# A new step order on every engine, landing semaphores by half, and the last batch's operands in other buffers

### Which function is being tuned?

```python
# block 0: group norm, spatial attention, projection, residual
h = group_norm(x, gn_w, gn_b)
q, k, v = conv1x1(h, wq, bq), conv1x1(h, wk, bk), conv1x1(h, wv, bv)
w = softmax(einsum('bcq,bck->bqk', q, k) / sqrt(C))
x1 = x + conv1x1(einsum('bqk,bck->bcq', w, v), wo, bo)
# block 2: channel attention and position attention of x1
att = einsum('bcn,bdn->bcd', x1, x1)
feat_e = einsum('bcd,bdn->bcn', softmax(max(att, -1) - att), x1)
att_s = softmax(einsum('bkn,bkm->bnm', conv1x1(x1, wb, bb), conv1x1(x1, wc, bc)))
feat_p = einsum('bcm,bnm->bcn', conv1x1(x1, wd, bd), att_s)
out = (beta * feat_e + x1) + (alpha * feat_p + x1)
```

### What does the change do?

The four lists of steps are new; the steps themselves are the same apart from where some buffers lie. The batch-3 part of TensorE's list, before (-) and after (+), and the start of it:

```diff
-    BG G.0.0 W V.0.0 S0.0.0 MEAN.1 S0.0.1 VAR.1 S0.0.2 V.0.1 S0.0.3 G.0.1 S0.0.4 S0.0.5 S0.0.6 O0.0.0x1 S0.0.7
+    BG G.0.0 W MEAN.1 S0.0.0 VAR.1 S0.0.1 S0.0.2 S0.0.3 G.0.1 V.0.0 S0.0.4 S0.0.5 V.0.1 S0.0.6 S0.0.7 O0.0.0x5
...
-    S2.2.6 O2.2.0x1 S2.2.7 O0.3.1x8 O2.2.1x1 XT.3.0 O2.2.1x1 XT.3.1 ATT.3 FBC.3 AT.3 O2.2.1x4 S2.3.0 O2.2.1x1
-    S2.3.1 ET.3 O2.2.1x2 S2.3.2 O2.2.1x1 S2.3.3 FD.3.0 S2.3.4 O2.3.0x2 S2.3.5 FD.3.1 S2.3.6 S2.3.7 O2.3.0x8
-    O2.3.1x10
+    O2.2.0x3 S2.2.7 O0.3.1x8 O2.2.1x2 XT.3.0 O2.2.1x1 XT.3.1 FBC.3 O2.2.1x2 S2.3.0 S2.3.1 O2.2.1x1 S2.3.2 ATT.3
+    AT.3 S2.3.3 S2.3.4 O2.2.1x1 S2.3.5 FD.3.0 S2.3.6 O2.2.1x2 S2.3.7 ET.3 O2.2.1x1 FD.3.1 O2.3.0x10 O2.3.1x10
```

A tile's place in the landing buffer goes by the sum it belongs to, so tiles of two sums may alternate, and each half of the buffer has semaphores of its own:

```diff
-        landed = several("landed", QT)
+        landed = [several(f"landed_{half}", QT) for half in range(2)]
-        def tile_of(block_no, b, j):
-            return TILE[f"S{block_no}.{b}.{j}"]
+        def turn_of(use):
+            name, (b, j) = numbers(use)
+            return SUM[f"O{name[1]}.{b}.{j // QT}"], j % QT
-            for n in range(len(TILE)):
-                k, j = divmod(n, QT)
-                if j == 0 and k >= 2:
+            for use, n in TILE.items():
+                k, j = turn_of(use)
+                if k >= 2:
                     sp.wait_ge(slab_high, (k - 1) * NT)
                     sp.wait_ge(slab_low, (k - 1) * NT)
                 sp.wait_ge(both_pieces, n + 1)
...
-                    pieces[:, n % 2, :, :].rearrange("p a n -> p (a n)")).then_inc(landed[j], 16)
+                    pieces[:, n % 2, :, :].rearrange("p a n -> p (a n)")).then_inc(landed[k % 2][j], 16)
```

The last batch's x1 parts and FD parts lie in other buffers, and its `x1h` waits for the last readers of xn instead of `x1_read`:

```diff
+        def x1_parts(b):
+            return (xn_h, xn_l) if b == BATCH - 1 else (x1_h, x1_l)
+        def fd_parts(b):
+            return (v_h, v_l) if b == BATCH - 1 else (fd_h, fd_l)
...
                     act.wait_ge(sum_done[m], sum_of(0, b, 1) + 1)
-                    if b:
+                    if b == BATCH - 1:
+                        for use in (f"S0.{b}.7", f"V.{b}.1"):
+                            full(use)
+                    elif b:
                         act.wait_ge(x1_read, b)
-                    high(x1_h[:, m, :], x1s[b % 2][:, m, :]).then_inc(x1_high, 1)
+                    high(x1_parts(b)[0][:, m, :], x1s[b % 2][:, m, :]).then_inc(x1_high, 1)
```

More of the change, by code:

```diff
@@ L31 @@
-    O0.3.0x2 S0.3.4 O0.3.0x1 S0.3.5 O0.3.0x1 S0.3.6 O0.3.0x1 S0.3.7 O2.2.0x7 S2.2.4 O2.2.0x1 S2.2.5 O2.2.0x1
-    S2.2.6 O2.2.0x1 S2.2.7 O0.3.1x8 O2.2.1x1 XT.3.0 O2.2.1x1 XT.3.1 ATT.3 FBC.3 AT.3 O2.2.1x4 S2.3.0 O2.2.1x1
-    S2.3.1 ET.3 O2.2.1x2 S2.3.2 O2.2.1x1 S2.3.3 FD.3.0 S2.3.4 O2.3.0x2 S2.3.5 FD.3.1 S2.3.6 S2.3.7 O2.3.0x8
-    O2.3.1x10
+    BG G.0.0 W MEAN.1 S0.0.0 VAR.1 S0.0.1 S0.0.2 S0.0.3 G.0.1 V.0.0 S0.0.4 S0.0.5 V.0.1 S0.0.6 S0.0.7 O0.0.0x5
+    G.1.0 O0.0.0x2 S0.1.0 S0.1.1 O0.0.0x1 S0.1.2 S0.1.3 O0.0.1x2 MEAN.2 O0.0.1x6 VAR.2 V.1.0 XT.0.0 V.1.1 XT.0.1
@@ new lines @@
+    FBC.0 ATT.0 FD.0.0 S2.0.0 G.1.1 S2.0.1 O0.1.0x1 S2.0.2 O0.1.0x2 S2.0.3 O0.1.0x3 AT.0 S0.1.4 FD.0.1 S0.1.5
+    ET.0 O0.1.0x2 S0.1.6 O2.0.0x2 S0.1.7 O2.0.0x1 S2.0.4 O2.0.0x5 G.2.0 S2.0.5 O2.0.0x2 S2.0.6 S2.0.7 S0.2.0
+    O0.1.1x4 S0.2.1 O0.1.1x3 S0.2.2 O0.1.1x1 V.2.0 O2.0.1x2 S0.2.3 G.2.1 XT.1.0 O2.0.1x2 XT.1.1 MEAN.3 FBC.1
+    O2.0.1x1 V.2.1 O2.0.1x2 S2.1.0 ATT.1 O2.0.1x1 S2.1.1 O2.0.1x2 S2.1.2 S0.2.4 O0.2.0x2 S2.1.3 AT.1 O0.2.0x2
+    S0.2.5 VAR.3 FD.1.0 O0.2.0x1 FD.1.1 S0.2.6 ET.1 O0.2.0x3 S0.2.7 O2.1.0x1 S2.1.4 S2.1.5 O2.1.0x5 S2.1.6 G.3.0
@@ new lines @@
+    S2.1.7 O2.1.0x4 S0.3.0 O0.2.1x3 S0.3.1 O0.2.1x2 S0.3.2 O0.2.1x3 S0.3.3 O2.1.1x2 XT.2.0 O2.1.1x1 XT.2.1
+    O2.1.1x3 V.3.0 FBC.2 G.3.1 V.3.1 O2.1.1x1 S2.2.0 O2.1.1x1 S2.2.1 O2.1.1x2 S2.2.2 ATT.2 O0.3.0x3 S2.2.3 AT.2
+    S0.3.4 FD.2.0 S0.3.5 O0.3.0x3 S0.3.6 S0.3.7 ET.2 S2.2.4 O0.3.0x2 FD.2.1 O2.2.0x5 S2.2.5 O2.2.0x2 S2.2.6
+    O2.2.0x3 S2.2.7 O0.3.1x8 O2.2.1x2 XT.3.0 O2.2.1x1 XT.3.1 FBC.3 O2.2.1x2 S2.3.0 S2.3.1 O2.2.1x1 S2.3.2 ATT.3
+    AT.3 S2.3.3 S2.3.4 O2.2.1x1 S2.3.5 FD.3.0 S2.3.6 O2.2.1x2 S2.3.7 ET.3 O2.2.1x1 FD.3.1 O2.3.0x10 O2.3.1x10
@@ L35 @@
 """.split()
 ACT_ORDER = """
[L38 to L61, removed]
+    ldx1.1 hG.0.0 hW exp0.0.0 a0.0.0 exp0.0.1 exp0.0.2 a0.0.1 hG.0.1 exp0.0.3 a0.0.2 hV.0.0 a0.0.3 exp0.0.4
+    exp0.0.5 a0.0.4 hV.0.1 cvh.0 cvh.1 cvh.2 cvh.3 xnh.1.0 xnh.1.1 cvh.4 cvh.5 exp0.0.6 cvh.6 a0.0.5 cvh.7
@@ new lines @@
+    a0.0.6 exp0.0.7 hG.1.0 a0.0.7 exp0.1.0 exp0.1.1 a0.1.0 cvh.8 cvh.9 cvh.10 cvh.11 a0.1.1 exp0.1.2 cvh.12
+    cvh.13 cvh.14 exp0.1.3 cvh.15 a0.1.2 a0.1.3 x1h.0.0 x1h.0.1 hV.1.0 hXT.0.0 hV.1.1 hXT.0.1 cvh.16 cvh.17
+    cvh.18 hFBC.0 cvh.19 cA.0 base.0.0 base.0.1 hFD.0.0 exp2.0.0 hG.1.1 a2.0.0 cvh.20 exp2.0.1 cvh.21 cvh.22
+    exp2.0.2 a2.0.1 cvh.23 a2.0.2 exp2.0.3 expE.0 exp0.1.4 hFD.0.1 a2.0.3 hET.0 a0.1.4 exp0.1.5 cvh.24 cvh.25
+    cvh.26 cvh.27 a0.1.5 exp0.1.6 xnh.2.0 xnh.2.1 cvh.28 exp0.1.7 cvh.29 cvh.30 a0.1.6 cvh.31 a0.1.7 exp2.0.4
@@ new lines @@
+    hG.2.0 a2.0.4 exp2.0.5 cvh.32 cvh.33 cvh.34 cvh.35 cvh.36 exp2.0.6 cvh.37 a2.0.5 cvh.38 cvh.39 exp2.0.7
+    a2.0.6 exp0.2.0 a2.0.7 exp0.2.1 a0.2.0 hV.2.0 exp0.2.2 cvh.40 cvh.41 a0.2.1 x1h.1.0 x1h.1.1 cvh.42 exp0.2.3
+    hG.2.1 hXT.1.0 cvh.43 cvh.44 cvh.45 hXT.1.1 a0.2.2 a0.2.3 hFBC.1 cvh.46 hV.2.1 base.1.0 cvh.47 base.1.1
+    exp2.1.0 cvh.48 cA.1 a2.1.0 cvh.49 exp2.1.1 cvh.50 cvh.51 exp2.1.2 a2.1.1 cvh.52 a2.1.2 exp0.2.4 cvh.53
+    cvh.54 exp2.1.3 cvh.55 ldx1.2 a0.2.4 expE.1 exp0.2.5 hFD.1.0 a2.1.3 hFD.1.1 a0.2.5 hET.1 exp0.2.6 cvh.56
@@ new lines @@
+    cvh.57 cvh.58 cvh.59 xnh.3.0 xnh.3.1 exp0.2.7 a0.2.6 a0.2.7 cvh.60 exp2.1.4 cvh.61 exp2.1.5 cvh.62 cvh.63
+    a2.1.4 hG.3.0 exp2.1.6 cvh.64 cvh.65 cvh.66 a2.1.5 cvh.67 a2.1.6 exp2.1.7 cvh.68 cvh.69 exp0.3.0 cvh.70
+    a2.1.7 cvh.71 exp0.3.1 a0.3.0 exp0.3.2 cvh.72 cvh.73 cvh.74 cvh.75 a0.3.1 a0.3.2 exp0.3.3 x1h.2.0 hXT.2.0
+    x1h.2.1 hXT.2.1 cvh.76 cvh.77 cvh.78 a0.3.3 cvh.79 base.2.0 hV.3.0 base.2.1 hFBC.2 hG.3.1 hV.3.1 cvh.80
+    cvh.81 exp2.2.0 cvh.82 cvh.83 exp2.2.1 a2.2.0 cA.2 a2.2.1 exp2.2.2 cvh.84 cvh.85 cvh.86 ldx1.3 exp2.2.3
@@ new lines @@
+    a2.2.2 expE.2 a2.2.3 exp0.3.4 hFD.2.0 cvh.87 exp0.3.5 a0.3.4 a0.3.5 cvh.88 exp0.3.6 cvh.89 hET.2 exp0.3.7
+    cvh.90 a0.3.6 cvh.91 hFD.2.1 exp2.2.4 a0.3.7 cvh.92 cvh.93 a2.2.4 cvh.94 cvh.95 exp2.2.5 cvh.96 cvh.97
+    exp2.2.6 cvh.98 a2.2.5 cvh.99 a2.2.6 cvh.100 cvh.101 exp2.2.7 cvh.102 cvh.103 a2.2.7 x1h.3.0 x1h.3.1 cvh.104
+    cvh.105 cvh.106 hXT.3.0 cvh.107 hXT.3.1 cvh.108 base.3.0 hFBC.3 cvh.109 cvh.110 base.3.1 exp2.3.0 cvh.111
+    exp2.3.1 a2.3.0 a2.3.1 cA.3 exp2.3.2 exp2.3.3 a2.3.2 exp2.3.4 a2.3.3 hFD.3.0 expE.3 exp2.3.5 a2.3.4 hET.3
@@ L62 @@
+    exp2.3.6 cvh.112 cvh.113 cvh.114 cvh.115 a2.3.5 hFD.3.1 a2.3.6 exp2.3.7 cvh.116 cvh.117 cvh.118 a2.3.7
+    cvh.119 cvh.120 cvh.121 cvh.122 cvh.123 cvh.124 cvh.125 cvh.126 cvh.127
 """.split()
 DVE_ORDER = """
-    bn.1 lG.0.0 lW lV.0.0 max0.0.0 spread.1 r0.0.0 max0.0.1 gvar.1 b0.0.0 max0.0.2 r0.0.1 xn.1.0 r0.0.2 xn.1.1
-    b0.0.1 lV.0.1 max0.0.3 b0.0.2 r0.0.3 lG.0.1 b0.0.3 max0.0.4 r0.0.4 max0.0.5 b0.0.4 cvl.0 cvl.1 cvl.2 cvl.3
-    max0.0.6 cvl.4 r0.0.5 r0.0.6 max0.0.7 b0.0.5 cvl.5 cvl.6 cvl.7 r0.0.7 b0.0.6 b0.0.7 lG.1.0 bn.2 fx.0.0.0
@@ L68 @@
[L68 to L91, removed]
-    r2.3.2 max2.3.4 r2.3.3 b2.3.2 max2.3.5 r2.3.4 max2.3.6 b2.3.3 lFD.3.1 r2.3.5 max2.3.7 b2.3.4 cvl.112 cvl.113
@@ L93 @@
-    cvl.114 cvl.115 r2.3.6 cvl.116 cvl.117 b2.3.5 cvl.118 b2.3.6 cvl.119 r2.3.7 fo.3.0.0 fo.3.0.1 b2.3.7 cvl.120
-    cvl.121 cvl.122 cvl.123 cvl.124 cvl.125 cvl.126 cvl.127 fo.3.1.1 fo.3.1.0
+    bn.1 lG.0.0 spread.1 lW max0.0.0 gvar.1 r0.0.0 max0.0.1 xn.1.0 b0.0.0 max0.0.2 r0.0.1 xn.1.1 max0.0.3 b0.0.1
+    r0.0.2 lG.0.1 r0.0.3 b0.0.2 lV.0.0 max0.0.4 b0.0.3 max0.0.5 r0.0.4 r0.0.5 b0.0.4 lV.0.1 cvl.0 cvl.1 cvl.2
+    cvl.3 max0.0.6 max0.0.7 cvl.4 cvl.5 cvl.6 r0.0.6 cvl.7 b0.0.5 b0.0.6 r0.0.7 lG.1.0 bn.2 b0.0.7 max0.1.0
@@ new lines @@
+    max0.1.1 r0.1.0 fx.0.0.1 fx.0.0.0 r0.1.1 cvl.8 cvl.9 cvl.10 cvl.11 max0.1.2 b0.1.0 max0.1.3 cvl.12 cvl.13
+    spread.2 b0.1.1 cvl.14 cvl.15 r0.1.2 r0.1.3 b0.1.2 fx.0.1.0 fx.0.1.1 gvar.2 b0.1.3 xn.2.0 xn.2.1 lV.1.0
+    lXT.0.0 lV.1.1 lXT.0.1 cvl.16 cvl.17 cvl.18 cvl.19 lFBC.0 sA.0 max2.0.0 lFD.0.0 r2.0.0 max2.0.1 lG.1.1
+    cvl.20 cvl.21 b2.0.0 max2.0.2 r2.0.1 max2.0.3 r2.0.2 cvl.22 b2.0.1 aA.0 minE.0 b2.0.2 max0.1.4 nE.0 cvl.23
+    r2.0.3 r0.1.4 lFD.0.1 b2.0.3 max0.1.5 lET.0 b0.1.4 fx.1.0.0 fx.1.0.1 r0.1.5 cvl.24 cvl.25 cvl.26 cvl.27
@@ new lines @@
+    max0.1.6 b0.1.5 r0.1.6 max0.1.7 cvl.28 max2.0.4 cvl.29 r0.1.7 cvl.30 cvl.31 b0.1.6 b0.1.7 r2.0.4 max2.0.5
+    lG.2.0 fo.0.0.0 fo.0.0.1 b2.0.4 cvl.32 cvl.33 cvl.34 cvl.35 max2.0.6 cvl.36 r2.0.5 cvl.37 max2.0.7 cvl.38
+    max0.2.0 b2.0.5 cvl.39 r2.0.6 max0.2.1 r2.0.7 b2.0.6 bn.3 b2.0.7 r0.2.0 max0.2.2 fx.1.1.0 fx.1.1.1 b0.2.0
+    r0.2.1 lV.2.0 cvl.40 cvl.41 cvl.42 cvl.43 r0.2.2 b0.2.1 max0.2.3 r0.2.3 lG.2.1 lXT.1.0 cvl.44 spread.3
+    cvl.45 lXT.1.1 b0.2.2 b0.2.3 cvl.46 lFBC.1 lV.2.1 cvl.47 max2.1.0 cvl.48 r2.1.0 sA.1 cvl.49 max2.1.1 b2.1.0
@@ new lines @@
```

(15 more changed lines are left out.)

32 lines of the change are left out of this document (19 added, 13 removed).

### Where does the old version spend its time?

How to read it: one execution, slowest core, us unless ns; L and a number is a source line. 1 busy time by engine, 2 the same in 40 slices (tenths; PEclk the granted TensorE clock), 3 DMA queues, 4 the chain that set the end, 5 groups by cost and what they waited for, 6 DMA issues and landing times.

```text
span 489.1 us, 5913 instructions
## 1 busy us (share of the span) xinstructions
PE 437.2 (89%) x2078; PEld 360.4 (74%) x2078; DVE 337.4 (69%) x555; ACT 299.7 (61%) x432; POOL 59.2 (12%) x52
## 2 busy tenths in 40 slices
...
GB/s 212 255 1 129 76 94 132 95 79 0 45 95 97 239 85 105 68 88 10 206 129 53 111 139 96 121 0 45 183 120 87 128 122 8 1 160 98 106 67 43
DMA packets 140396, 48.03 MB, mean 98 GB/s; under 512 B 135824, under 2 KB 137296, under 8 KB 140368
## 3 DMA queue, kind: packets, MB, share of 16 engines
...
...
## 4 chain that ended last, share of the span: by engine, by line
PE 73%; DVE 7%; issue 5%; POOL 5%; DMA 4%; ACT 4%; SPq 0%; POOLq 0%; ACTq 0%; DVEq 0%
PE sum_ps L731 12%; PE sum_ps L732 11%; PE sum_ps L733 11%; PE score_ps L731 10%; PE score_ps L732 9%; PE score_ps L733 9%; DMA land<-pieces 3%; PE score_ps L843 3%; PE score_ps L873 3%; POOL xn_l L343 2%; DVE pieces L618 2%; POOL x_l L348 2%; DMA x<-in_L_conv_wo_dram 2%; DVE negmax L602 1%; ACT exps L415 1%
## 5 line engine op out<-in xcount | busy, mean ns | idle before, releaser
L415 ACT ACTIVATE exps<-score_ps,negmax 128x1024 f32<-128x1024 f32 x64 | 71.2, 1112 | 65.0 <-DVE negmax L602 41.3
L434 ACT ACTIVATE pt_h<-land 128x512 fp32r<-128x512 f16 x128 | 75.9, 625 | 40.6 <-PE sum_ps L733 25.5
L602 DVE TENSOR_REDUCE negmax<-score_ps 128x1 f32<-128x1024 f32 x64 | 78.0, 1221 | 28.5 <-PE score_ps L733 20.0
L628 DVE TENSOR_SCALAR pt_l<-land 128x512 fp32r<-128x512 f16 x128 | 63.0, 518 | 36.9 <-PE sum_ps L733 29.8
L618 DVE SCALAR_TENSOR_TENSOR pieces<-exps,recip,pieces 128x1024 f16<-128x1024 f32 x64 | 81.8, 1280 | 6.3 <-ACT pieces L424 6.0
L424 ACT ACTIVATE pieces<-exps,recip 128x1024 f16<-128x1024 f32 x64 | 72.9, 1142 | 16.2 <-DMA land<-pieces 10.4
L731 PE MATMUL sum_ps<-pt_h,fd_h 128*128 128x512 f32 x128 | 53.0, 414 | 11.8 <-ACT pt_h L434 11.8
L731 PE MATMUL sum_ps<-pt_h,v_h 128*128 128x512 f32 x128 | 52.0, 406 | 8.0 <-ACT pt_h L434 5.9
L731 PE MATMUL score_ps<-xn_h,g_h 128*128 128x512 f32 x128 | 51.0, 399 | 2.8 <-DVE g_l L516 2.8
L732 PE MATMUL sum_ps<-pt_l,fd_h 128*128 128x512 f32 x128 | 51.9, 405 | 0.0
L733 PE MATMUL sum_ps<-pt_h,fd_l 128*128 128x512 f32 x128 | 51.7, 404 | 0.0
...
(10 more groups left out here) (128 smaller groups left out, 804.9 us busy)
## 6 DMA issues: line engine op xcount, KB each, us to landing
...
land<-pieces SPq DMA_TRANSPOSE x64, 4.4
...
```

What stands on the lines that cost most here:

```text
L415: act.activation(exps[:, n % 2, :], score_ps[s][:, :], ACT.Exp, bias=negmax[:, n % RING:n % RING + 1], scale=1.0, accum_out=rowsum[:, n % ...
L434: act.activation(pt_h[:, n % SLABS, :], land[:, k % 2, 0, t, :], ACT.Copy, scale=1.0 / PIECE)\
L602: dve.tensor_reduce(negmax[:, n % RING:n % RING + 1], score_ps[s][:, :], AX.X, ALU.max, negate=True)\
L628: dve.tensor_scalar(pt_l[:, n % SLABS, :], land[:, k % 2, 1, t, :], 1.0 / PIECE, None, ALU.mult)\
```

### How long did it take before?

| | before |
|---|---|
| time, median of 3 (lowest to highest) | 496.11 us (493.33 to 499.03) |
| profiled execution, its own time | 490.88 us |
| profiled execution, span | 489.1 us |
| mean granted TensorE clock | 0.958 |
| PE busy | 437.2 us (89%) |
| DVE busy | 337.4 us (69%) |
| ACT busy | 299.7 us (61%) |
| POOL busy | 59.2 us (12%) |
| PE's share of the chain that ended last | 73% |

### Faster or slower?

The edit saved 6.8% of the run time.

| | before | after |
|---|---|---|
| time, median (lowest to highest) | 494.81 us (493.33 to 499.03) | 461.81 us (461.41 to 463.19) |
| ratio to before, 95% interval | | 0.9325 (0.9261 to 0.939) |
| profiled execution, its own time | 490.88 us | 461.76 us |
| profiled execution, span | 489.1 us | 459.8 us |
| mean granted TensorE clock | 0.958 | 0.979 |

A forecast was written before the change was run, and what follows sets the result against it. The prediction took TensorE to bound the kernel, busy 437.2 of 489.1 us, with the last batch's softmax tiles setting the end. Its sum was 496.1 - 7 - 1 - 3 = 485 us, put at 486 us, range 478 to 495 us.

The forecast's parts named there:

- TensorE's idle time: Whole kernel: TensorE's 52 us idle are what a new order can give back; about 10 us, before the first scores, stay unchanged.
- the last batch: Last batch's eight softmax tiles set the end; they start an estimated 7 us earlier, and the kernel ends 7 us earlier.
- x1 need not wait for the sum of batch 2: Last batch: its x1 no longer waits for that sum to read the old one; part of the 7 us earlier start.
- the channel and projection steps: Last batch: the last two channel and projection steps now fill the wait for the landing; no size of its own.
- the middle: Waits of the middle, some 18 us of TensorE: 3 us come back, the rest becomes new waits in other places.
- the clock: End of the kernel: less work at a lowered clock, which was 0.54 and 0.77 from 440 to 460 us; 1 us less.
- the way to a slower kernel: ScalarE and VectorE steps moved forward block others; four 4 us waits give 502 us; chance 0.08 for slower by over 1%.

### Why was the prediction too small?

**The cause.** The new order of the steps, in the buffers that it needs, is worth 33.0 us (494.8 to 461.8 us). With all new buffers and semaphores and the old lists the span was 489.3 us against 489.1 us: without the order they do nothing. With the new lists and the old x1 and FD buffers, and the three places of the lists that these demand, the kernel took 468.9 us, a ratio of 0.952: most of the gain does not need these buffers.

What the order takes away is first of all this: before, in five places TensorE waited for the first unpacked slab of an attention sum, 17.6 us in all; in the changed kernel no such wait is left. In four of them the unpacking stood in ScalarE's list behind a step that waited itself. Twice that was an exponential whose buffer was not free yet, because VectorE's low piece of two tiles earlier was not made (waits of 4.0 and 4.3 us). Once it was a copy of the next batch's normalised input, ahead of which ScalarE was idle for 1.9 us (a wait of 2.9 us), and once a copy of a product that TensorE had only just made (1.9 us). The fifth wait, 4.6 us, was the last landing itself. One of the five was tested alone: moving its unpackings ahead of one exponential in the kernel before, and nothing else, cut the wait from 4.0 to 2.1 us and the span by 3.3 us. The others are read from the trace and not tested one by one.

That ScalarE holds a ready step behind a waiting one is what the Trainium skill says too (TensorE: Matmul & The Clock Gate, section "Architectural detail: the array is 16× 32×32, not 1× 128×128": the queues of ScalarE and VectorE are strictly first in, first out). The trace agrees: in the kernel before, ScalarE sat idle for 1.8 us ahead of the exponential at 383.03 us with the unpacking behind it, and ran the unpacking directly after it. With the two swapped it unpacked 1.8 us earlier.

**Right: TensorE's idle time is what an order can give back.** The prediction put 52 us of it on the table, 10 us of them at the start. 21.1 us came back, and the 8 us wait at the start stayed.

**Near in size, partly by luck: the last batch.** The forecast was 7 us, all of it from an earlier start of the last eight softmax tiles. With the old lists from the last tile of batch 2 on, the kernel took 471.8 us, so the last block is worth about 10 us by the medians, and by the traces 9.5 us: the stretch from there to the end fell from 95.7 to 86.2 us. Only 4.0 us of that are the earlier start of the first tile; 5.3 us are a faster pace (34.6 to 29.3 us from the first tile's exponential to the last's), which the forecast did not have. So one part was too large and another was missing. That x1 need not wait for the sum of batch 2 was counted rightly: with the old buffer ScalarE waited 7.2 us instead of 3.9 us, and the first tile came 3 us later. It takes both, since this buffer gave nothing with the old lists. The wait for the last landing, 4.6 us, is gone, but the channel and projection steps do not fill it, as was forecast: they end at 426.6 us, 2 us ahead of the last exponential. The whole next-to-last sum runs during that landing, from 426.6 to 440 us, where before it had begun 9 us ahead of the exponential. As more of the two sums is left at that time, from the last exponential to the end it takes 31.2 us, hardly less than the 31.4 us before.

**Wrong: the middle.** The prediction saw some 18 us of waits there, gave 3 us back and put the rest down to new waits in other places. This is the step that failed. From 20 us to the exponential of the last tile of batch 2 TensorE's idle time fell from 19.6 to 7.0 us, some 13 us instead of 3, and at that exponential the changed kernel was 19.8 us ahead. About 4 us of the other 7 are 19 fewer matmuls at the lower clock, and about 3 us come from ScalarE being closer behind TensorE (13 fewer matmuls had run when it started). With the new lists only up to that tile the kernel took 471.8 us, ratio 0.958, and with the new lists only up to the middle of batch 2 it took 484.7 us, ratio 0.984. The waits that the changed kernel has there are three of 1.1 to 3.0 us and one of 0.9 us, 6.8 us together, against about 20 us before. Taking most of the waits as given back would have been right; the discount to 3 us had no row behind it.

**Wrong: the clock.** The prediction took 1 us. TensorE's busy time fell by 8.2 us with the same matmuls. In the timeline of the kernel before, 53 matmuls of 512 columns in six stretches start 0.43 us apart instead of 0.23, each stretch just behind a wait of 1.9 to 4.6 us; in the changed kernel there are 19 in four stretches. 34 fewer at 0.2 us each are 7 us. These are the two levels of 1.2 and 2.4 GHz. The Trainium skill (TensorE: Matmul & The Clock Gate, section "Wait — 56ns, not 53.3ns?") has 426.7 ns and 215.7 ns for the spacing at the two levels; the trace has 0.43 us at the lower, and 0.23 us at the upper, a little above the page.

**Not met: the way to a slower kernel.** The prediction feared four new waits of 4 us behind moved steps, for 502 us. The longest new waits are 3.3 us (scores for VectorE's low part of fc) and 3.0 us (transposes of x1 for its low part of v). They are in the kernel of 462 us, and the next thing to look at.

The sum with the measured terms: 9.5 us for the last block and 19.8 us ahead of it, each with its share of the clock, are the 29.3 us between the spans. The medians differ by 33.0 us, as the other executions of the kernel before took longer (493.3 to 499.0 us) than the profiled one (490.9 us), and those of the changed kernel lie within 1.5 us of theirs.
